# Attention and feed-forward block: early score operands, split second score stage, and a two-engine last layer norm

## The edit

- The last K tile is computed with its four token blocks interleaved, chunk by chunk, so that a chunk of x comes free in all four blocks at once (semaphore xf). The Q operands of block 0 are loaded into the freed memory while it runs, then the first four K operands without their last 256 columns. Those columns are written into the slots by the eviction of the K tile's first token block, and are stored to DRAM from there.
- S of block 1 is cut in two halves of eight jobs. The first runs between S and P of block 0, with the softmax of block 0 beside it (three tiles a job, jobs 2 to 7). The second stays behind O of block 0, with the first layer norm of block 0 in jobs 9 to 14, three tiles a job (before: two tiles a job, in jobs 1 to 8 of 16).
- Blocks take turns with two score regions, and the Q operands of block 1 are loaded in S of block 0. The ternarizing of the second weight (80 pieces) starts in P of block 0 and is spread over 61 steps.
- The last five of the 16 tiles of the last layer norm go to GpSimd, with a copy of the mean in SBUF, and their stores to another queue.

```diff
-SEQ = [("S", 0), ("P", 0), ("O", 0), ("S", 1), ("F", 0), ("G", 0),
-       ("P", 1), ("O", 1), ("S", 2), ("F", 1), ("G", 1),
-       ("P", 2), ("O", 2), ("S", 3), ("F", 2), ("G", 2),
-       ("P", 3), ("O", 3), ("F", 3), ("G", 3)]
 NJOBS = {"S": 16, "P": 16, "O": 16, "F": 40, "G": 16}
...
+def stage(k, g):
+    return (k, g, 0, NJOBS[k])
+
+
+SEQ = [stage("S", 0), ("S", 1, 0, 8), stage("P", 0), stage("O", 0), ("S", 1, 8, 16),
+       stage("F", 0), stage("G", 0),
+       stage("P", 1), stage("O", 1), stage("S", 2), stage("F", 1), stage("G", 1),
+       stage("P", 2), stage("O", 2), stage("S", 3), stage("F", 2), stage("G", 2),
+       stage("P", 3), stage("O", 3), stage("F", 3), stage("G", 3)]
...
-CTX = RH + 32768
+SLOT, RH, RE, RY, TMP = 0, 32768, 114688, 147456, 180224
 UR = [RH + 65536 + 4096 * i for i in range(3)]
...
         return bh(RING + (n % NRING) * 2048 + piece * 1024, 512)
+
+    def reg(g):
+        return RE if g % 2 == 0 else RY
+
+    def ctx(g):
+        return RH if g == 0 else RH + 32768
+
+    def qreg(g):
+        return RH + 32768 if g == 1 else RH
+
...
+    def ln1_part(g, j):
+        if g == 0:
+            return range(0)
+        if g == 1:
+            return range(3 * (j - 9), min(3 * (j - 8), 16)) if 9 <= j < 15 else range(0)
+        return range(2 * j - 2, 2 * j) if 1 <= j < 9 else range(0)
+
+    def soft_part(j):
+        return range(3 * (j - 2), min(3 * (j - 1), 16)) if 2 <= j < 8 else range(0)
...
+    BSTEPS = [("S", 0, _j) for _j in range(16)] + [("S", 1, _j) for _j in range(8)]
+    BSTEPS += [("P", 0, _j) for _j in range(6)]
...
+        USTEP[BSTEPS[_k - 50]].append(("b", _k))
+    QSTEPS = [("P", 0, _j) for _j in range(10, 16)] + [("O", 0, _j) for _j in range(16)]
+    QSTEPS += [("S", 1, _j) for _j in range(8, 16)] + [("F", 0, _j) for _j in range(31)]
+    for _k in range(80):
+        USTEP[QSTEPS[_k * len(QSTEPS) // 80]].append(("q", _k))
+    ULIST = [u for w in WHAT for u in USTEP[w]]
...
+        def q_load(g, c):
+            e.dma_start(out=bh(qreg(g) + c * 8192, 4096),
+                        in_=qd[g * 128:(g + 1) * 128, c * 4096:(c + 1) * 4096]).then_inc(sm["l_q%d" % c], 16)
+
+        for c in range(4):
+            e.wait_ge(sm["xf"], 5 + c)
+            q_load(0, c)
+        for i in range(5):
+            e.wait_ge(sm["qs%d" % i], 16 * (25 if i < 4 else 24))
+        for m in range(4):
+            e.dma_start(out=slot_of(m)[:, 0:3840],
+                        in_=kd[m * 128:(m + 1) * 128, 0:3840]).then_inc(sm["l_s%d" % m], 16)
         e.wait_ge(sm["pj"], J0)
         e.wait_ge(sm["k_2"], 64)
-        for i in range(5):
-            e.wait_ge(sm["qs%d" % i], 16 * (26 if i < 3 else 25))
-        e.wait_ge(sm["o_s"], 16 * 16)
-        for i in range(4):
-            e.wait_ge(sm["ts%d" % i], 16 * 20)
-        e.wait_ge(sm["t_a"], 130)
-
-        def q_load(g):
...
+                if m == 6:
+                    e.wait_ge(sm["o_s"], 16 * 16)
+                    for i in range(4):
+                        e.wait_ge(sm["ts%d" % i], 16 * 20)
+                    e.wait_ge(sm["t_a"], 130)
                 slot = SLOT + (m % 4) * 8192
                 sem = sm["l_s%d" % (m % 4)]
                 if k == "S":
-                    e.dma_start(out=bh(slot, 4096), in_=kd[j * 128:(j + 1) * 128, :]).then_inc(sem, 16)
...
+                    e.dma_start(out=slot_of(m), in_=vd[j * 128:(j + 1) * 128, :]).then_inc(sem, 16)
                 elif k == "O":
-                    e.dma_start(out=bh(slot, 4096), in_=wod[j * 128:(j + 1) * 128, :]).then_inc(sem, 16)
+                    e.dma_start(out=slot_of(m), in_=wod[j * 128:(j + 1) * 128, :]).then_inc(sem, 16)
                     if j >= 2:
                         x_load(g, j - 2)
...
                         e.wait_ge(sm["us1"], 16 * 40)
                     e.dma_start(out=b8(slot, 5120), in_=qpr[j * 128:(j + 1) * 128, :]).then_inc(sem, 16)
-                if k == "P" and j == 8 and g < 3:
-                    q_load(g + 1)
+                if k == "P" and j == 8 and 0 < g < 3:
+                    e.wait_ge(sm["pj"], JN[("G", g - 1, 15)] + 1)
+                    for c in range(4):
+                        q_load(g + 1, c)
+        for dc in range(11, 16):
+            e.wait_ge(sm["m_z"], dc - 10)
+            e.dma_start(out=out_t[dc * 128:(dc + 1) * 128, 1536:2048],
+                        in_=bf(reg(3) + dc * 2048, 512)).then_inc(sm["m_o"], 16)
...
                     x += 1
-            if key == ("S", 0):
-                for kc in range(16):
-                    soft(0, kc)
+        e.wait_ge(sm["m_c"], 1)
+        e.wait_ge(sm["g_y"], 64)
+        e.wait_ge(sm["g_q"], 64)
+        for dc in range(11, 16):
+            y = bf(reg(3) + dc * 2048, 512)
+            e.tensor_tensor(y, y, T(7), op=AL.subtract).then_inc(sm["m_t"], 1)
+        e.wait_ge(sm["m_r"], 4)
+        e.wait_ge(sm["m_t"], 5)
+        for dc in range(11, 16):
+            y = bf(reg(3) + dc * 2048, 512)
+            e.tensor_tensor(y, y, T(13), op=AL.mult).then_inc(sm["m_z"], 1)
 
@@ -603,6 +645,11 @@
                 e.wait_ge(sm["q_2"], i + 1)
                 e.dma_start(out=qd[sb * 128:(sb + 1) * 128, hc * 1024:(hc + 1) * 1024],
                             in_=bh(buf, 1024)).then_inc(sm["qs%d" % (i % 5)], 16)
+            elif i == 124:
+                e.wait_ge(sm["k_2"], 61)
+                e.dma_start(out=kd3[:, 0:4, 3840:4096],
+                            in_=slots().rearrange("p (m c) -> p m c", m=4)[:, :, 3840:4096]).then_inc(
+                                sm["k_s"], 16)
...
                 else:
-                    e.activation(quad(QST[i % 5])[:, :, 0, :],
+                    e.activation(last_k(0) if i == 124 else quad(QST[i % 5])[:, :, 0, :],
                                  bk.rearrange("p (t k) -> p t k", t=4),
                                  AF.Copy, scale=C63).then_inc(sm["k_1"], 1)
-                if i >= 2:
+                if 2 <= i < 124:
                     store(n - 2)
+                if i == 123:
+                    store(n - 1)
+                    store(n)
+                if i > 124:
+                    store(n - 1)
                 if i % 8 == 6:
...
+                e.copy(T(7), pb[6]).then_inc(sm["m_c"], 1)
             e.wait_ge(sm["m_v"], g + 1)
             e.activation(T(13), T(13), AF.Sqrt).then_inc(sm["m_d"], 1)
 
...
                     if g == 0 and j == 0:
                         e.wait_ge(sm["k_2"], 64)
-                    e.copy(bf(RE + j * 2048, 512), bk).then_inc(sm["s_e"], 1)
-                    if g > 0 and j == 0:
+                    if g == 0 and j == 8:
+                        e.wait_ge(sm["o_s"], 16 * 16)
+                    if g >= 2 and j == 0:
+                        e.wait_ge(sm["m_o"], 16 * 16 * (g - 1))
+                    e.copy(bf(reg(g) + j * 2048, 512), bk).then_inc(sm["s_e"], 1)
+                    if g == 1:
+                        for kc in soft_part(j):
+                            exp_tile(0, kc)
+                    if g > 0 and j == (8 if g == 1 else 0):
                         ln1_stat(g - 1)
-                    if g > 0 and 1 <= j < 9:
-                        ln1_tile(g - 1, 2 * j - 2)
-                        ln1_tile(g - 1, 2 * j - 1)
...
                     e.activation(T(5 + i % 2), T(5 + i % 2), AF.Identity,
                                  bias=bu[:, 32 + j:33 + j]).then_inc(sm["p_b"], 1)
                     e.wait_ge(sm["p_b"], i + 1)
-                    e.activation(bh(CTX + j * 2048, 512), T(5 + i % 2), AF.Copy, scale=R64).then_inc(sm["p_1"], 1)
+                    e.activation(bh(ctx(g) + j * 2048, 512), T(5 + i % 2), AF.Copy, scale=R64).then_inc(sm["p_1"], 1)
...
                     e.wait_ge(sm["k_1"], i - 63)
-                    e.tensor_tensor(quad(QST[i % 5])[:, :, 1, :],
+                    e.tensor_tensor(last_k(1) if i == 124 else quad(QST[i % 5])[:, :, 1, :],
                                     pb[bank_of(n)].rearrange("p (t k) -> p t k", t=4),
-                                    quad(QST[i % 5])[:, :, 0, :], op=AL.subtract).then_inc(sm["k_2"], 1)
+                                    last_k(0) if i == 124 else quad(QST[i % 5])[:, :, 0, :],
+                                    op=AL.subtract).then_inc(sm["k_2"], 1)
                 t = i // 8
...
-            for dc in range(a, b):
-                ln1_mul(g, dc)
-            for dc in range(a, b):
-                ln1_lo(g, dc)
+            for a in range(0, len(part), 2):
+                for dc in part[a:a + 2]:
+                    ln1_mul(g, dc)
+                for dc in part[a:a + 2]:
+                    ln1_lo(g, dc)
 
...
                     if j == 0:
+                        if g == 1:
+                            soft_max(0)
                         if g > 0:
                             e.wait_ge(sm["sm_b"], g)
...
+                        e.tensor_tensor(T(0), T(0), bf(reg(g) + j * 2048, 512), op=AL.max).then_inc(sm["s_m"], 1)
```

(177 more changed lines are left out.)

87 lines of the change are left out of this document (41 added, 46 removed).

## What the kernel has to compute

```python
def _L0_attn_ref(hidden_states, w_qkv, b_qkv, w_out, b_out):
    scaling = jnp.sqrt(jnp.asarray(Hc, hidden_states.dtype))
    qkv = jnp.einsum('bsh,oh->bso', hidden_states, w_qkv) + b_qkv
    q, k, v = jnp.split(qkv, 3, axis=-1)
    scores = jnp.einsum('bqh,bkh->bqk', q, k) / scaling
    probs = jax.nn.softmax(scores, axis=-1)
    context = jnp.einsum('bqk,bkh->bqh', probs, v)
    return jnp.einsum('bsh,oh->bso', context, w_out) + b_out
...
def ternarize_weight(w):
    abs_mean = jnp.maximum(jnp.mean(jnp.abs(w)), 1e-05)
    thr = 0.7 * abs_mean
    q = jnp.where(w > thr, one, jnp.where(w < -thr, -one, jnp.zeros((), dtype=w.dtype)))
    return w + jax.lax.stop_gradient(q * abs_mean - w)
h = jnp.einsum('bsd,hd->bsh', x, ternarize_weight(w_fc))
h = jnp.square(jax.nn.relu(h))
return jnp.einsum('bsh,dh->bsd', h, ternarize_weight(w_proj))
...
x = _layernorm(x + attn(x)); x = _layernorm(x + ffn(x))
```

## The kernel as it stood

| | |
|---|---|
| median of 3 executions | 5200.54 us (5171.27 to 5263.8) |
| profiled execution | 5167.94 us, span of its slowest core 5166.1 us |
| spans of the eight cores | 5145.8 to 5166.1 us |
| PE busy | 4921.4 us, 95% |
| VectorE (DVE) busy | 1694.2 us, 33% |
| ScalarE (ACT) busy | 1200.0 us, 23% |
| GpSimd (POOL) busy | 702.2 us, 14% |
| DMA | 725.39 MB, mean 140 GB/s |

### Profiler output for the unedited kernel

How to read it: one execution, slowest core, us unless ns; L and a number is a source line. 1 busy time by engine, 2 the same in 40 slices (tenths; PEclk the granted TensorE clock), 3 DMA queues, 4 the chain that set the end, 5 groups by cost and what they waited for, 6 DMA issues and landing times.

```text
span 5166.1 us, 60205 instructions; the slowest of 8 cores (5145.8 to 5166.1 us)
## 1 busy us (share of the span) xinstructions
PE 4921.4 (95%) x22620; PEld 2224.1 (43%) x22620; DVE 1694.2 (33%) x2160; ACT 1200.0 (23%) x1816; POOL 702.2 (14%) x840
## 2 busy tenths in 40 slices
PE   4899799999979999999999999999999999989997
PEld 1344344444434444444444444444444444434443
DVE  5544323554533267820123231012322102232102
ACT  4422244333323322210012221011222001221100
POOL 1000010121112152301111000111100011110011
PEclk9999899999989999999999999999999999999998
DMA  6587676788864876521264111126411113611111
GB/s 191 155 235 220 172 213 193 230 244 252 239 227 168 268 264 207 183 71 41 72 232 171 56 39 49 41 100 219 167 44 39 49 37 113 196 51 39 50 36 43
DMA packets 244415, 725.39 MB, mean 140 GB/s; under 512 B 22944, under 2 KB 88480, under 8 KB 207264
## 3 DMA queue, kind: packets, MB, share of 16 engines
q1 hardware_dynamic: 102048, 448.87, 27.1%
q0 software_dynamic: 56064, 205.55, 13.0%
q10 hardware_dynamic: 86016, 67.13, 4.0%
HBM read 616.60 MB, written 104.86 MB: 140 GB/s over the span
## 4 chain that ended last, share of the span: by engine, by line
PE 86%; DMA 7%; DVE 4%; ACT 1%; issue 1%; POOL 0%; SPq 0%; ACTq 0%; DVEq 0%; POOLq 0%
PE pb L1288 34%; PE pb L1289 34%; PE pb L1250 7%; PE pb L1252 7%; DMA af<-wqk 3%; PE pb L1216 2%; PE pb L1218 2%; DMA af<-wpr 1%; DMA af<-wfc 1%; DVE st L905 1%; DMA ah<-vd 1%; ACT af L522 0%; DVE ah L810 0%; DVE st L799 0%; DMA af<-wv 0%
## 5 line engine op out<-in xcount | busy, mean ns | idle before, releaser
L1288 PE MATMUL pb<-ah,a 128*128 128x512 f16 x5120 | 1942.2, 379 | 11.3 <-DVE ah L1059 9.7
L1289 PE MATMUL pb<-ah,a 128*128 128x512 f16 x5120 | 1942.2, 379 | 0.0
L1288 PE MATMUL pb<-ah,ah 128*128 128x512 f16 x3072 | 1168.8, 380 | 45.8 <-DMA ah<-kd 33.4
L1289 PE MATMUL pb<-ah,ah 128*128 128x512 f16 x3072 | 1168.6, 380 | 0.0
L1250 PE MATMUL pb<-ah,ah 128*128 128x512 f16 x2048 | 779.5, 381 | 8.7 <-DVE ah L918 8.7
L1252 PE MATMUL pb<-ah,ah 128*128 128x512 f16 x2048 | 779.3, 380 | 0.0
L1288 PEld LDWEIGHTS pb<-ah,a 128*128 128x128 fp8e4 x5120 | 501.4, 98 | 619.0 <-issue 17.2
L1289 PEld LDWEIGHTS pb<-ah,a 128*128 128x128 fp8e4 x5120 | 501.3, 98 | 605.8 <-issue 3.9
L1288 PEld LDWEIGHTS pb<-ah,ah 128*128 128x128 f16 x3072 | 301.4, 98 | 414.8 <-issue 55.8
L1289 PEld LDWEIGHTS pb<-ah,ah 128*128 128x128 f16 x3072 | 301.4, 98 | 365.9 <-issue 6.9
L1216 PE MATMUL pb<-ah,ah 128*128 128x512 f16 x1024 | 393.1, 384 | 16.9 <-DVE ah L810 10.2
(11 more groups left out here) (146 smaller groups left out, 3096.9 us busy)
## 6 DMA issues: line engine op xcount, KB each, us to landing
af<-wfc POOLq DMA_DIRECT2D x160, 512.0 KB, 6.2
af<-wpr POOLq DMA_DIRECT2D x160, 512.0 KB, 5.5
ah<-kd SPq DMA_DIRECT2D x64, 1024.0 KB, 6.1
ah<-vd SPq DMA_DIRECT2D x64, 1024.0 KB, 5.8
ah<-wod SPq DMA_DIRECT2D x64, 1024.0 KB, 5.9
a<-qfc SPq DMA_DIRECT2D x160, 256.0 KB, 2.6
a<-qpr SPq DMA_DIRECT2D x64, 640.0 KB, 4.0
af<-wqk SPq DMA_DIRECT2D x64, 512.0 KB, 5.6
```

What stands on the lines that cost most here:

```text
L1288: e.matmul(bk, stat(k, m, c, 0), moving(k, c, 0), start=c == 0, stop=False)
L1289: mm = e.matmul(bk, stat(k, m, c, 1), moving(k, c, 1), start=False, stop=c == nchunk - 1)
```

## Expected

TensorE, busy for 95% of the span, was taken as the bound, so only gaps could close. 29 + 20 + 7 - 12 = 44 us of 5200 were to be gained; 5148 us was expected, range 5108 to 5192 us.

## Measured

Faster: a run takes 0.55% less time than it did.

The changed kernel is faster by 0.55%: the ratio to the kernel before is 0.9945, 95% interval 0.9923 to 0.9967. Over 15 executions of each its lowest time is 5143.51 us against 5167.38 us. The median of all 15 is 5512.18 us (before: 5263.8 us), because in most of them, the profiled one (5411.0 us) among them, the cores of one die or of both had a lower granted clock, as happens to either kernel; the ratio leaves those executions out.

What follows compares the result with a forecast made beforehand.

Steps and rivals of the forecast that it cites:

- Loads under the last K tile: Start of block 0's scores: early Q and K loads remove the 33.4 us operand wait, 4 us kept, 29 us gained.
- the strongest way to be slower: Early loads delay last K stores, waits of 30 us or more; crowded layer norm costs another 30 us; about 5215 us.
- Eight score jobs over the softmax: Between block 0's scores and 1740 us: eight jobs, 55 us, cover the softmax; 20 of 23 us lost come back.
- The crowded layer norm: First layer norm of block 0: 69 us of VectorE work against 8 jobs of 6.9 us; feed-forward starts 12 us late.
- Five tiles of the last layer norm on GpSimd: Last layer norm, 16 tiles at 1.4 us each: five fewer on VectorE give 7 us.

## Afterwards

### Why the prediction was only partly right

The changed kernel is 0.55% faster, 28 us of 5170 us (17 to 40 us by the interval), and the cause is the early loading of the first score operands: TensorE's wait for them fell from 33.4 to 3.6 us, and with the loads put back behind the last K store the kernel was 33 us slower, no faster than before (ratio 1.0008). The last layer norm on two engines adds 4.5 us. The split of the second score stage, which was to add 8 us, cost 8.8 us in waits instead. Together that is 25.5 us in waits and in the tail of the slowest cores' profiles. The matmuls at half clock behind the waits, 31 instead of 37, make by an estimate from their spacing another 1 us.

- **The time and its range.** 5148 us with 5108 to 5192 us was given. The executions that the ratio compares took 5143.51 to 5149.99 us. The median of all 15, 5512.18 us, is far outside: the range took the three executions known of the kernel before (5171.27 to 5263.8 us) as all the spread there is, while over 15 executions that kernel reached 6151.26 us. The size of the gain, 1.0% forecast and 0.55% measured, was too high. That 5148 us lies among the fastest executions is luck: it was counted from a median of 5200.54 us, 33 us above that kernel's lowest time, and 52 us were taken off where the terms add up to 44 us and 28 us were measured. The two errors cancel.
- **Loads under the last K tile.** Forecast: the wait of 33.4 us for the first K operands goes, with some 4 us kept, 29 us gained. This step was right. The wait was 3.6 us, and with the loads put back behind the last K store it was 42.9 us and the kernel 33 us slower than the changed one (ratio 1.0008 against 0.9945). Loads and evictions that leave 30 us of waits there were named as the strongest way to be slower; no core waited more than 4.1 us ahead of its first score.
- **Eight score jobs over the softmax.** Forecast: of 23 us lost between 1636.8 and 1740 us, 20 us come back. This step failed by its size. The 23 us were what a stretch of 103.2 us has beyond 371 matmuls at 0.216 us. Of them only 16.1 us were waits, 8.9 us for vd, the V operands, and 7.2 us for VectorE:

```profile
PE pb L1288 <- DMA ah<-vd: 8.9, 2, 4.9
PE pb L1288 <- DVE ah L1026: 3.6, 1, 3.6
PE pb L1306 <- DVE af L1012: 1.9, 1, 1.9
PE pb L1298 <- DVE af L1099: 1.7, 1, 1.7
```

The rest was 27 matmuls behind these waits at half clock, some 5 us more than at the full one, and the transposes and broadcasts of the softmax on PE itself, 3.6 us busy. These last stay wherever the softmax stands. Of the 16.1 us, 2.6 us are left in the changed kernel, at the first context job. And 5.9 us came new: the Q operands of block 1, 4 MB, were now loaded in the score stage of block 0, ahead of the K operands of score job 9 in the same queue, which took 26.26 us to land. With the four loads spread over four jobs that wait was gone on all cores. In waits the step is worth 16.1 - 2.6 - 5.9 = 7.6 us and not 20.
- **The crowded layer norm.** Forecast: VectorE has 69 us of work in a half stage of 55 us, so the feed-forward stage starts 12 us late. The mechanism was right and the size too small: 16.4 us, and seven matmuls of 0.52 to 0.63 us behind it, where TensorE's granted clock was 0.51 after it had stood idle. Without the ternarizing of the second weight in that half stage the wait was 3.2 us and the kernel 12 us faster by the ratio, 16.1 us by the lowest time. The terms of the forecast gave 69 - 55 = 14 us, of which it wrote 12. The other 2 us are small differences: the statistics were ready some 14 us after the start of the half stage (12 forecast), and the 57 us from there held one ternarizing less than counted, but 6.1 us in which VectorE waited for ScalarE between its own operations. The group of the layer norm's last operation in that stretch (busy, mean ns of one, idle before it) has both:

```profile
L1115 DVE TENSOR_TENSOR ah<-af,ah 128x512 f16<-128x512 f32 x16 | 10.6, 690 | 6.1 <-ACT ah L734 6.1
```

- **The two together.** The split was counted as 20 - 12 = 8 us gained. It is 7.6 - 16.4 = 8.8 us lost in waits, and with the split alone undone the kernel had 16.9 us of PE waits instead of 28.4 us and was 11 us faster in its lowest time (5132.16 against 5143.51 us) and 13 us by the ratio. The intervals of the ratios (0.9892 to 0.9946 and 0.9923 to 0.9967) overlap; the waits of the eight cores (14.5 to 19.9 us and 24.7 to 34.9 us) do not.
- **Five tiles of the last layer norm on GpSimd.** Forecast: 7 us, from 1.4 us a tile. It gave 4.5 us in the profiles: the tail took 33.1 us instead of 37.6 us (33.0 us in the kernel with the second score stage whole), and 38.3 us with VectorE alone. The step took VectorE's time for a tile as fixed. But its multiplication, with two SBUF sources, took 0.97 us while GpSimd multiplied, and 0.69 us alone. This chain shows it, first one beside GpSimd's multiplication and then one after it had ended at 5399.3 us:

```profile
5398.19 0.61 DVE af L1138
5398.89 0.97 DVE af L1140
...
5403.35 0.69 DVE af L1140
```

The subtraction, whose second source is in PSUM, stayed at 0.61 us in this chain throughout. The ends of the multiplications show what the 0.97 us are (us from the start of the span):

| VectorE's multiplication starts | GpSimd's instruction under way then ends | VectorE's ends |
|---|---|---|
| 5389.94 | 5390.95 (its last subtraction) | 5391.50 |
| 5392.20 | 5392.62 (its first multiplication) | 5393.17 |
| 5393.87 | 5394.29 (its second) | 5394.84 |

VectorE's ended 0.55 us after GpSimd's each time, and GpSimd's next one ended 1.12 us after VectorE's (5392.62 and 5394.29 us); without the other in the way VectorE's multiplication took 0.69 us and GpSimd's subtraction 1.26 us. So the two took turns, and the 0.28 us is what was left of GpSimd's instruction. The six longer multiplications, 0.87 us and five times 0.28 us, cost 2.3 us, most of what is missing from the 7 us. The Trainium skill says the same in "SBUF — State Buffer", section "Who interferes with whom": a VectorE instruction with two SBUF inputs contends with a GpSimd instruction that reads SBUF, for a shared pair of ports that is an exclusive lock; one with at most one SBUF input, outside the 2-port perf modes, does not contend. The trace agrees with both: the turns above, and the 0.61 us of the subtraction.

### What to carry to other kernels

Work that fills a gap of TensorE has to come from somewhere, and the stage it leaves is shorter for all that is hung on it: count the other engine's work there, with the idle time between dependent operations, before it is moved. Of a gap, count as removable the waits and what the matmuls behind them lose to the lower clock; transposes and broadcasts inside it move along. A bulk load placed early in a queue delays the small load behind it, so issue it in pieces between the loads that the next jobs need.

### What the runs showed of the hardware that was not expected

VectorE and GpSimd held each other up in both directions. VectorE's f32 multiplication of 128x512 took 0.97 us (the first one 1.56 us) instead of 0.69 us. GpSimd's took 1.53 us (the first) and 1.71 us, 1.67 us in the mean, where its subtractions of the same shape took 1.26 us, most of them beside VectorE's reciprocal, which reads one tile. The same lengths stand in the kernel whose second score stage is not split. The length of TensorE's slow stretch did not follow the length of the wait before it: after 3.6 us without a matmul the granted clock was half for 5.4 us (matmuls 0.43 us apart from 1498.26 to 1503.69 us), after 16.4 us for 2.9 us (1975.28 to 1978.14 us). The Trainium skill, in "TensorE: Matmul & The Clock Gate", section "What's actually happening", names the same two levels, 1.2 and 2.4 GHz, with the lower one after idle time; the trace agrees, with 0.43 and 0.22 us between matmuls of 512 columns.
